# Weight loads on ScalarE's queue, a full-height mask product per head, and five key blocks in two equal pieces

**Trace summary.** How to read it: one execution, slowest core, us unless ns; L and a number is a source line. 1 busy time by engine, 2 the same in 40 slices (tenths; PEclk the granted TensorE clock), 3 DMA queues, 4 the chain that set the end, 5 groups by cost and what they waited for, 6 DMA issues and landing times.

```text
span 640.3 us, 16854 instructions
## 1 busy us (share of the span) xinstructions
PE 575.7 (90%) x7136; PEld 486.3 (76%) x7136; DVE 462.5 (72%) x764; ACT 434.8 (68%) x601; POOL 453.3 (71%) x387
## 2 busy tenths in 40 slices
PE   6999999977889999999999999999999978774896
PEld 4878889856768878788787888878878757663475
DVE  4685766867678778777787877877787755518796
ACT  0624311277798787898888889779888887801794
POOL 5034435639989989998997998899799768633121
PEclk9999999999999999999999999999999998966799
DMA  9160004009999999999999999999999999970001
GB/s 289 45 193 0 2 22 87 1 26 181 179 182 179 186 190 192 183 189 197 194 186 189 190 183 203 190 187 195 190 185 162 182 199 180 196 135 1 1 26 41
DMA packets 317195, 91.79 MB, mean 143 GB/s; under 512 B 305984, under 2 KB 316224, under 8 KB 317120
## 3 DMA queue, kind: packets, MB, share of 16 engines
q1 hardware_dynamic: 317120, 90.72, 81.5%
HBM read 13.11 MB, written 1.05 MB: 22 GB/s over the span
## 4 chain that ended last, share of the span: by engine, by line
PE 36%; POOL 22%; DMA 17%; DVE 13%; ACT 7%; issue 5%; SPq 1%; POOLq 0%; ACTq 0%; DVEq 0%
POOL p_lo L499 15%; DMA pT_lo<-p_lo 15%; PE PS L1159 11%; PE PS L1409 5%; DVE small L1011 3%; PE PS L1292 3%; PE PS L1426 3%; POOL roped L488 3%; ACT probs L665 2%; PE PS L1269 2%; PE PS L1274 2%; PE PS L1270 2%; POOL roped L485 2%; ACT p_hi L674 2%; PE PS L1182 2%
## 5 line engine op out<-in xcount | busy, mean ns | idle before, releaser
L499 POOL TENSOR_TENSOR p_lo<-probs,p_hi 128x1280 f16<-128x1280 f32 (+7 forms) x128 | 303.8, 2393 | 45.8 <-DMA pT_lo<-p_lo 26.8
L665 ACT ACTIVATE probs<-PS,small 128x640 f32<-128x640 f32 (+7 forms) x256 | 173.9, 744 | 47.8 <-DVE small L1011 43.9
L1011 DVE TENSOR_REDUCE small<-PS 128x2 f32<-128x1280 f32 (+7 forms) x128 | 172.8, 1351 | 26.5 <-PE PS L1409 24.9
L674 ACT CAST p_hi<-probs 128x1280 f16<-128x1280 f32 (+7 forms) x128 | 145.6, 1162 | 7.5 <-DMA pT_hi<-p_hi 7.3
L1409 PE MATMUL PS<-k_hi,q_hi 64*128 64x512 f32 (+2 forms) x384 | 75.2, 386 | 9.6 <-ACT probs L665 8.0
L1426 PE MATMUL PS<-v_hi,pT_hi 128*128 128x65 f16 x1152 | 79.2, 195 | 2.1 <-DMA pT_hi<-p_hi 1.7
L1430 PE MATMUL PS<-v_lo,pT_hi 128*128 128x64 f16 x1152 | 79.0, 195 | 0.0
L1426 PEld LDWEIGHTS PS<-v_hi,pT_hi 128*128 128x128 f16 x1152 | 73.8, 99 | 6.2 <-issue 3.9
L1409 PE MATMUL PS<-k_lo,q_hi 64*128 64x512 f32 (+2 forms) x384 | 78.4, 402 | 0.0
L1430 PEld LDWEIGHTS PS<-v_lo,pT_hi 128*128 128x128 f16 x1152 | 72.8, 98 | 0.4
L1409 PE MATMUL PS<-k_hi,q_lo 64*128 64x512 f32 (+2 forms) x384 | 67.4, 345 | 0.0
(11 more groups left out here) (197 smaller groups left out, 1342.7 us busy)
## 6 DMA issues: line engine op xcount, KB each, us to landing
wgu_nat<-L_ffn_w_gate_up SPq DMA_DIRECT2D x2, 1024.0 KB, 9.1
wkq_nat<-L_attn_wq SPq DMA_DIRECT2D x8, 256.0 KB, 3.4
wo_nat<-L_attn_wo SPq DMA_DIRECT2D x8, 256.0 KB, 3.6
x<-L_attn_x SPq DMA_DIRECT2D x4, 256.0 KB, 3.6
wdn_nat<-L_ffn_w_down SPq DMA_DIRECT2D x1, 1024.0 KB, 11.1
wfc_nat<-L_ffn_w_fc SPq DMA_DIRECT2D x1, 1024.0 KB, 5.6
wpj_nat<-L_ffn_w_proj SPq DMA_DIRECT2D x1, 1024.0 KB, 7.6
pT_hi<-p_hi SPq DMA_TRANSPOSE x64, 5.6
```

What stands on the lines that cost most here:

```text
L499: nc.gpsimd.tensor_tensor(p16_lo[G % 2][:, cols], probs[G % 2][:, cols], p16_hi[G % 2][:, cols], ALU.subtract).then_inc(p_lo_done, 1)
L665: nc.scalar.activation(probs[G % 2][:, start:start + w], PS[:, src:src + w], ACT.Exp, bias=nmax[:, 4 * (G % 2) + u:4 * (G % 2) + u + 1]).t ...
L674: nc.scalar.copy(p16_hi[G % 2][:, cols], probs[G % 2][:, cols]).then_inc(p_hi_done, 1)
L1011: nc.vector.tensor_reduce(nmax[:, first:first + 2], both_heads(part)[:, :, 0:blocks(G, part) * P], AX.X, ALU.max, negate=True).then_inc(nm ...
```

**Old kernel.**

| what | value |
|---|---|
| time, median of 3 runs | 640.86 us (640.26 to 642.29) |
| time of the profiled execution | 642.07 us |
| its span | 640.3 us |
| PE busy | 575.7 us (90%) |
| PE weight loads busy | 486.3 us (76%) |
| DVE busy | 462.5 us (72%) |
| ACT busy | 434.8 us (68%) |
| POOL busy | 453.3 us (71%) |
| share of 16 DMA engines, queue 1 | 81.5% |
| chain that ended last, by engine | PE 36%, POOL 22%, DMA 17%, DVE 13%, ACT 7% |

**Reference program.**

```python
xq = (x @ wq).reshape(Bx, Tx, N_HEAD, HEAD_DIM)
xk = (x @ wk).reshape(Bx, Tx, N_KV_HEAD, HEAD_DIM)
...
scores = jnp.einsum('bqhd,bkhd->bhqk', xq, xk) * scale
causal = jnp.tril(jnp.ones((Tx, Tx), dtype=bool))
scores = jnp.where(causal[None, None], scores, -jnp.inf)
probs = jax.nn.softmax(scores, axis=-1)
out = jnp.einsum('bhqk,bkhd->bqhd', probs, xv).reshape(Bx, Tx, N_HEAD * HEAD_DIM)
return out @ wo
```

**Change tried.** The loads of wk and wq for groups 2 to 7 and all loads of wo are issued by ACT instead of SyncE, after the first part's p_hi of the same step. The mask was four products of 64 rows for each part (two for each head), ahead of the last of the three score products; it becomes one product of 128 rows for each head, ahead of all score products in part 0 and behind all of them in part 1. Where a part has five blocks (640 columns), it was made in pieces of 512 and 256 columns; it becomes two pieces of 320, which lie at column 192 of their two banks' 1024. POOL's making of the mask matrices becomes shorter.

```diff
@@ -53,8 +53,8 @@
     xnT_hi = sb("xnT_hi", 8, [KC, T], F32R)
     xnT_lo = sb("xnT_lo", 16, [KC, T], F32R)
     identf = sb("identf", 24, [P], F32)
-    mask_rows = [sb("mask_rows0", 24.5, [P], BF16), sb("mask_rows1", 207.5, [P], BF16)]
-    pick_rows = [sb("pick_rows0", 24.75, [P], BF16), sb("pick_rows1", 25, [P], BF16)]
+    masked = sb("masked", 24.5, [P], BF16)
+    picked = sb("picked", 24.75, [P], BF16)
     stats = sb("stats", 25.25, [6 * NT], F32)
     moments = sb("moments", 25.4375, [4, 2 * NT], F32)
     small = sb("small", 25.6875, [64], F32)
...
@@ -318,10 +318,18 @@
         SCORE_BANK = ((0, 2), (4, 5))
         Q_SCALE = HEAD ** -0.5
 
-        def both_heads(part):
+        def score_pieces(G, part):
+
+            width = blocks(G, part) * P
+            if width == 640:
+                return 192, [(0, 320), (320, 320)]
+            return 0, [(c, min(width - c, BANK)) for c in range(0, width, BANK)]
+
+        def both_heads(G, part):
 
             first, second = SCORE_BANK[part]
-            return bank(first, 2 * (second - first)).rearrange("p (a n) -> p a n", a=2)
+            at = score_pieces(G, part)[0]
+            return bank(first, 2 * (second - first)).rearrange("p (a n) -> p a n", a=2)[:, :, at:at + blocks(G, part) * P]
 
         def o_cols(oT, m):
 
@@ -358,10 +366,6 @@
                 sp.dma_start(wkq_nat[:, :, HEAD:KQ],
                              rows(wq_b)[:, :, 4 * g * HEAD:4 * (g + 1) * HEAD]).then_inc(wkq_landed, 16)
 
-            def load_wo(g):
-                sp.dma_start(wo_nat[:], wo_b[2 * g * P:2 * (g + 1) * P, :].rearrange("(c p) n -> p c n", p=P))\
-                  .then_inc(wo_landed, 16)
-
             sp.wait_ge(tern_done, 2)
             load_wkq(0)
             sp.wait_ge(gate_up_done, 2 * NF)
...
@@ -382,14 +386,6 @@
                 sp.dma_start(pT_lo[G % 3][:], p16_lo[G % 2][:], transpose=True).then_inc(pT_lo_landed[G % 3], 16)
 
             for G in range(STEPS):
-                g, n, p, r = of_step(G)
-                if n == 0 and g + 2 < NG:
-                    sp.wait_ge(wkq_split, g + 2)
-                    load_wkq(g + 2)
-                if n == 4:
-                    if g:
-                        sp.wait_ge(wo_split, g)
-                    load_wo(g)
                 if G >= 3:
                     sp.wait_ge(pv_done, G - 2)
                 transpose_hi(G)
...
@@ -426,25 +418,12 @@
             for j in range(NT // 2):
                 rstd_pair(0, j, LN_EPS)
 
-            nc.gpsimd.affine_select(out=shifted[:], in_=shifted[:], compare_op=ALU.not_equal, fill=1.0, base=-HEAD,
+            nc.gpsimd.affine_select(out=scratch[:], in_=scratch[:], compare_op=ALU.is_ge, fill=MASKED, base=0,
                                     pattern=[[-1, P]], channel_multiplier=1).then_inc(const_step, 1)
-            nc.gpsimd.affine_select(out=spread[:], in_=spread[:], compare_op=ALU.not_equal, fill=1.0, base=HEAD,
-                                    pattern=[[-1, P]], channel_multiplier=1).then_inc(const_step, 1)
-            for b, shift in enumerate((0, -HEAD, HEAD)):
-                nc.gpsimd.affine_select(out=scratch[2 + b][:], in_=scratch[2 + b][:], compare_op=ALU.is_ge,
-                                        fill=MASKED, base=shift, pattern=[[-1, P]],
-                                        channel_multiplier=1).then_inc(const_step, 1)
-            pool.wait_ge(const_step, 11)
+            pool.wait_ge(const_step, 3)
             pool.wait_ge(const_ready, 1)
-            low, high = slice(0, HEAD), slice(HEAD, P)
-            nc.gpsimd.tensor_copy(pick_rows[0][low, :], identf[low, :])
-            nc.gpsimd.tensor_copy(pick_rows[0][high, :], shifted[high, :])
-            nc.gpsimd.tensor_copy(pick_rows[1][low, :], spread[low, :])
-            nc.gpsimd.tensor_copy(pick_rows[1][high, :], identf[high, :])
-            nc.gpsimd.tensor_copy(mask_rows[0][low, :], scratch[2][low, :])
-            nc.gpsimd.tensor_copy(mask_rows[0][high, :], scratch[3][high, :])
-            nc.gpsimd.tensor_copy(mask_rows[1][low, :], scratch[4][low, :])
-            nc.gpsimd.tensor_copy(mask_rows[1][high, :], scratch[2][high, :]).then_inc(masks_ready, 1)
+            nc.gpsimd.tensor_copy(picked[:], identf[:])
+            nc.gpsimd.tensor_copy(masked[:], scratch[:]).then_inc(masks_ready, 1)
             pool.wait_ge(masks_ready, 1)
 
             for j in range(NT // 2):
...
@@ -613,6 +592,18 @@
                     nc.scalar.copy(cs[:].rearrange("p t n -> p (t n)"), bank(6, 2)).then_inc(cs_kept, 1)
 
 
+            def load_wkq(g):
+                act.wait_ge(wkq_split, g)
+                act.dma_start(wkq_nat[:, :, 0:HEAD], rows(wk_b)[:, :, g * HEAD:(g + 1) * HEAD]).then_inc(wkq_landed, 16)
+                act.dma_start(wkq_nat[:, :, HEAD:KQ],
+                              rows(wq_b)[:, :, 4 * g * HEAD:4 * (g + 1) * HEAD]).then_inc(wkq_landed, 16)
+
+            def load_wo(g):
+                if g:
+                    act.wait_ge(wo_split, g)
+                act.dma_start(wo_nat[:], wo_b[2 * g * P:2 * (g + 1) * P, :].rearrange("(c p) n -> p c n", p=P))\
+                   .then_inc(wo_landed, 16)
+
             def split_wkq_high(g):
                 act.wait_ge(wkq_landed, 32 * (g + 1))
                 if g:
...
@@ -661,7 +652,7 @@
                 act.wait_ge(nmax_done, 2 * G + part + 1)
                 if G >= 2 and u == 0:
                     act.wait_ge(p_lo_done, 2 * (G - 2) + 2)
-                src = SCORE_BANK[part][a] * BANK
+                src = SCORE_BANK[part][a] * BANK + score_pieces(G, part)[0]
                 nc.scalar.activation(probs[G % 2][:, start:start + w], PS[:, src:src + w], ACT.Exp,
                                      bias=nmax[:, 4 * (G % 2) + u:4 * (G % 2) + u + 1]).then_inc(exp_done, 1)
 
@@ -706,6 +697,10 @@
                 p_high(G, 0)
                 if n == 5 and g + 2 < NG:
                     split_wkq_high(g + 2)
+                if n == 0 and g + 2 < NG:
+                    load_wkq(g + 2)
+                if n == 4:
+                    load_wo(g)
                 if n == 2 and g:
                     split_wo_high(g - 1)
             p_high(STEPS - 1, 1)
...
@@ -1008,7 +1003,7 @@
 
                 first = 4 * (G % 2) + 2 * part
                 dve.wait_ge(scores_done, 2 * G + part + 1)
-                nc.vector.tensor_reduce(nmax[:, first:first + 2], both_heads(part)[:, :, 0:blocks(G, part) * P],
+                nc.vector.tensor_reduce(nmax[:, first:first + 2], both_heads(G, part),
                                         AX.X, ALU.max, negate=True).then_inc(nmax_done, 1)
 
             def normalise_o(G, b):
@@ -1394,20 +1389,32 @@
                 i, width = q_tile(G, part), blocks(G, part) * P
                 rows_of = (slice(0, HEAD), slice(HEAD, P))
                 q_cols = slice(i * P, (i + 1) * P)
-                for c0 in range(0, width, BANK):
-                    w = min(width - c0, BANK)
+                offset, pieces = score_pieces(G, part)
+
+                def mask(start, stop):
+
+                    at = offset + width - P
+                    for a in range(2):
+                        b = bank(SCORE_BANK[part][a] + at // BANK)
+                        ended = nc.tensor.matmul(b[:, at % BANK:at % BANK + P], picked[:], masked[:], start=start,
+                                                 stop=stop, skip_group_check=True)
+                    return ended
+
+                if part == 0:
+                    mask(True, False)
+                for c0, w in pieces:
+                    ends = c0 + w == width
+                    at = offset + c0
                     cols = slice(c0, c0 + max(w, 256))
-                    dst = [bank(SCORE_BANK[part][a] + c0 // BANK)[:, 0:max(w, 256)] for a in range(2)]
+                    dst = [bank(SCORE_BANK[part][a] + at // BANK)[:, at % BANK:at % BANK + max(w, 256)] for a in range(2)]
                     pairs = ((q_hi[p], k_hi[g % 2]), (q_lo[p], k_hi[g % 2]), (q_hi[p], k_lo[g % 2]))
                     for m, (q, k) in enumerate(pairs):
-                        if m == 2 and c0 + w == width:
-                            for picked, masked in zip(pick_rows, mask_rows):
-                                for a in range(2):
-                                    nc.tensor.matmul(dst[a][:, w - P:w], picked[rows_of[a], :], masked[rows_of[a], :],
-                                                     start=False, stop=False, skip_group_check=True)
                         for a in range(2):
                             last = nc.tensor.matmul(dst[a], q[rows_of[a], q_cols], k[rows_of[a], cols],
-                                                    start=m == 0, stop=m == 2)
+                                                    start=m == 0 and not (part == 0 and ends),
+                                                    stop=m == 2 and not (part == 1 and ends), skip_group_check=True)
+                if part == 1:
```

(6 more changed lines are left out.)

**Predicted.** No engine alone was taken to bound the attention steps: PE, POOL, ACT and DMA were all heavily used. Moved loads and PE savings gave 4 to 6 us each, about 9 us together: 632 us, range 625 to 640.

**Effect.** The edit saved 1.4% of the run time.

The kernel after takes 632.25 us (median of 4 runs, 630.89 to 633.29) against 641.36 us for the kernel before in the same comparison (4 runs, 640.26 to 642.29). The ratio is 0.986, with a 95% interval of 0.9839 to 0.9882: about 9.1 us less. The profiled execution's span goes from 640.3 to 628.9 us; that is 11.4, more than the medians give, since the profiled execution before (642.07) lies near the slow end of its runs and the one after (630.89) is the fastest of its four.

The account below looks back on a forecast made before the run.

Parts of the forecast that it names:

- 12 us of issue on SyncE's queue: Attention steps: six wk/wq load pairs, 7 us, plus eight wo loads, 5 us; a third to a half counted as gain.
- The strongest way to a slower kernel: ACT's 20 load issues delay exponentials by some 0.6 us each, costing 12 us, ending at 644 us; slower had chance 0.06.
- 0.08 us for each of 128 score parts: PE's mask: two full-height products at 0.11 us replace four half-height ones at 0.19, saving 10 us of PE.
- The 0.19: Claimed cost in us of four half-height mask products: third score product ends at 405.77 instead of 405.58 without mask.
- a third to a half: Share of the 13 us PE saving counted as gain, since POOL is 12 us behind PE in 300 and transposes stay.
- priced a full-height product by its columns: PE's mask: a full-height product of 128 columns should take 0.055 us, two 0.11.
- The 2.6 us of PE: Five-block parts in 320 + 320 columns drop 128 columns from three products in 16 steps, at 0.055 us each.

**Why the prediction was right, and where its steps were off.**

Forecast were 632 us with a range of 625 to 640; measured are 632.25.

- **The main cause.** The kernel is faster because two things were taken out of the step of the causal attention. The larger is the issue of the weight loads between two DMA transposes on SyncE's queue: with the loads moved to ACT's queue alone the kernel took 636.5 us against 641.5, and when loads of 2 KB, whose issue takes as long, were put in their old places besides, it took 642.9. The other is PE's time for the mask: with the full-height mask products alone it took 637.8 us. Together with the pieces of 320 the mask gave 4.3 us, the loads 5.0, and the change as a whole 9.1.
- **The loads.** The prediction counted 12 us of issue on SyncE's queue, of which 4 to 6 would reach the end. That step held: 5.0 us did. In the trace of before the 18 loads between the first transpose and the last take 10.7 us of rows. With the loads alone moved these rows are gone, the transposes' rows add up to as much as before (398.7 and 398.3 us), and the gaps between the rows grow from 17.5 to 22.2 us: about half of the time set free came back as waiting. The larger of these gaps (over 0.2 us) stand ahead of the transpose of p_lo, 7.4 us before and 13.0 with the loads moved, and nearly all of them end 0.03 us after POOL has made its p_lo. The Trainium skill, page "Perfetto Trace Analysis", section "Optimizing DMA Performance", names as one way to be bound by DMA that the issuing engine's track is solid with DMA rows, and says that such a row is the making of descriptors and not the moving of data. The trace agrees in part: the transposes' issues fill 398.3 of 426.5 us, and a load of 2 KB took 0.58 us of issue (median), one of 64 KB 0.58; but the issue of a transpose was not of fixed length, as the last section shows.
- **ACT as the new place for them.** The strongest way to a slower kernel was that ACT's 20 issues would delay its exponentials, ending at 644 us. It did not happen: in the trace of after a pair of issues of 0.38 and 0.66 us lies under two exponentials that follow each other without a gap, ACT has no idle time at any of the 20, and with the loads alone moved the kernel gained the 5.0 us.
- **The mask.** The prediction sized it at 0.08 us for each of 128 score parts, 10 us of PE, by taking four half-height products at 0.19 us and two full-height ones at 0.11. This step was mis-sized: with the mask alone changed PE's score sequences became 6.6 us shorter in 64 steps. The 0.19 was read from the end of the product behind them, which the profile only models; from start to start the four lengthen the distance of their neighbours by 0.10 (0.21 us instead of 0.11). The step with six and three blocks shows the rest. Counted from the start of the product ahead of the scores to the start of part 1, part 0 takes 1.59 us before and 1.60 after: there a full-height pair at the start costs as much as the four half-height products in the middle did. Part 1, from there to the first product behind it, gains 0.10, with 0.92 and 0.82 us. These are the rows, first of before, then of after:

```profile
404.04 0.31 PE L1159 MATMUL PS<-wkq_lo,xnT_hi 128*128 128x320 f32 x1
...
405.63 0.45 PE L1409 MATMUL PS<-k_hi,q_hi 64*128 64x384 f32 x2
...
406.55 0.42 PE L1159 MATMUL PS<-wkq_hi,xnT_hi 128*128 128x320 f32 x1
```

```profile
396.79 0.31 PE L1154 MATMUL PS<-wkq_lo,xnT_hi 128*128 128x320 f32 x1
...
398.39 0.45 PE L1413 MATMUL PS<-k_hi,q_hi 64*128 64x384 f32 x2
...
399.21 0.39 PE L1154 MATMUL PS<-wkq_hi,xnT_hi 128*128 128x320 f32 x1
```

Over all kinds of steps part 0 gains 0.04 us and part 1 0.06. The end result still came out, in part by luck: the saving was smaller than the ten counted, but 3.7 us of the 6.6, over half, reached the end, where a third to a half had been counted.
- **The place of the mask.** The prediction priced a full-height product by its columns, wherever it stands. With the same two products in the middle of the scores the kernel took 648.7 us against 641.1 before; at the ends it took 637.8 against 641.5. Beside products of 64 rows each change over to 128 rows and back costs PE about 0.1 us each way beyond the columns (q_lo to mask 0.21 us where two such products follow each other by 0.11; mask to k_lo 0.22 us for two products of 128 columns). At the ends PE changes over anyhow, since what stands there has 128 rows. The Trainium skill, page "TensorEngine Tiling (Array Packing)", section "Tiling Modes", says "Mode switching requires drain"; the trace agrees, with 3.00 us for a score sequence that changes over in its middle against 2.44 for one that doesn't (both behind a projection).
- **The pieces of 320.** The 2.6 us of PE that the prediction counted are there, 2.8 as measured (2.14 us instead of 2.31 in each of 16 steps), but the kernel with them alone took 641.4 us against 641.5. The prediction let a third to a half through, 0.9 to 1.3 us; none was measured, and the interval ends at 1.2, so most of that range is not excluded.

What stays open: how much of a PE saving reaches the end isn't one number. Of 6.6 us taken away 3.7 arrived (2.1 to 5.1 by the interval), of 29 us added only 7.6, of 2.8 in one kind of step none that was measured. That PE had idle time to fill, 17 us in the 300 of the middle, bears on the second; which step's wait swallows which saving was not followed. The small loads kept the number of pieces of the real ones, so the time of issue and the pieces themselves were not told apart. Nor was it taken apart whether SyncE's queue or the 16 DMA engines behind it set the length of a transpose's issue.

**What to carry to other kernels.**

Look at the timeline of the queue that issues the transposes as at an engine: if its rows stand end to end, every further DMA on it pushes the next transpose back by its issue, however few bytes it moves. Here about half of that time reached the end. A queue whose engine hides it (here ACT under its exponentials) is the place for it. Put a full-height product beside other full-height ones, not between products of half the height. Price a small product by the distance between the starts of its neighbours, not by an end that the profile models.

**What the runs showed of the hardware that was not expected.**

- A plain load of 2 KB in 256 pieces of 8 bytes holds SyncE's queue for 0.37 to 0.83 us (median 0.58), one of 64 KB in 256 pieces for 0.58. What stands ahead counts: in the kernel before the five loads of 64 KB that follow a transpose took 0.58 to 0.89 us to issue, the three ahead of the first of these transposes 0.37 to 0.38. On ACT's queue, where no transpose stands, the same load took 0.37 to 0.42.
- The issue of one DMA transpose of 18 blocks of 128x128 takes 2.4 to 4.8 us of SyncE's queue, and the 128 add up to 398.3 us in the kernel before but to 382.4 in the slower one with the mask in the middle. It goes with the transpose ahead: in the kernel before, of the 55 issues of 3.2 us or more 25 end within 0.2 us of the landing of the transpose ahead of them, of the 72 shorter ones none. So rows that fill a queue can be waiting in part, and a full queue does not by itself show that issuing is the limit.
- Two full-height products of 128 columns between half-height ones took 0.43 us from start to start of their neighbours, four half-height ones 0.21.
